# Expert-layer bias term summed on GpSimd instead of multiplied on TensorE

## The diff under test

The transposes of the weights and the ten bias products on TensorE are gone, with VectorE's two copies of the transposed weights. A DMA at the start of the stage spreads all eight rows of `b2` over 125 partitions. Once the weights are known, GpSimd multiplies each expert's row by that expert's weight for all five tiles at once and adds the products up: eight multiplications and seven additions, each of 125x1280. They use the memory of `xln` and `dev`, which nothing reads any more by then. VectorE adds the sum to the accumulator at the same place as before, out of SBUF in place of PSUM.

```diff
--- before.py
+++ after.py
@@ -628,7 +628,6 @@
         gate_b = sb(whole, "gate_b", [TP, 2, NE])
         wg_sb = sb(whole, "wg_sb", [P, KF, NE])
         b1_sb = sb(whole, "b1_sb", [NE * KH, P])
-        b2_sb = sb(whole, "b2_sb", [NE, F])
         (n_in,) = sems(whole, "n_in")
         raw_in = sems(whole, "raw_in0", "raw_in1")
         w1e_hi, w1e_lo, w2e_hi, w2e_lo = sems(whole, "w1e_hi", "w1e_lo", "w2e_hi", "w2e_lo")
@@ -675,7 +674,6 @@
                         sp.dma_start(gate_b[:, n, :], spread(v, NE)).then_inc(n_in, 16)
                     sp.dma_start(wg_sb[:], Wg.rearrange("(k p) e -> p k e", p=P)).then_inc(n_in, 16)
                     sp.dma_start(b1_sb[:], b1.rearrange("e (m p) -> (e m) p", p=P)).then_inc(n_in, 16)
-                    sp.dma_start(b2_sb[:], b2).then_inc(n_in, 16)
 
                 @block.gpsimd
                 def _(pool):
@@ -876,7 +874,8 @@
             expert_id = sb(s, "expert_id", [TP, NT, NE])
             rt = sb(s, "rt", [TP, 5, NT, NE])
             rs1 = sb(s, "rs1", [TP, 8, NT])
-            wT = sb(s, "wT", [NE, NT, TP])
+            b2_bc = sb(s, "b2_bc", [TP, NE, F])
+            bias_sum, bias_term = xln, dev
             b1e = [sb(s, f"b1e{b}", [P, KH]) for b in range(2)]
             hid = [sb(s, f"hid{b}", [P, 314]) for b in range(4)]
             hT_hl = [[sb(s, f"hT{b}_{n}", [P, KH, NPAD], F32R) for n in ("hi", "lo")] for b in range(2)]
@@ -893,15 +892,14 @@
             p_xnT = [bank[:, 0:KF * TP].rearrange("p (k n) -> p k n", k=KF)
                      for bank in (p_h[0], p_h[1], p_h[2], p_b, p_y01[0])]
             p_b1T = p_y01[1][:, 0:NE * KH]
-            b2_bank = (p_a, p_b, p_h[0])
             p_log = p_b[0:TP, 0:NT * NE].rearrange("p (t e) -> p t e", t=NT)
-            (ids2_ok, chain2, aggT_psum, bn_done, var_ok, std3_ok, scale_ok, shift_ok, yT_ok, back_psum, joined, eps_ok, std4_ok, x1_ok, ln_done, xn_ok, xnT_psum, xnT_hi, xnT_lo, log_psum, log_ok, exp_ok, weight_ok, wT_psum, wT_ok,
-             b1_psum, b1T_ok, b2_psum, b2_ok, pad_ok, h_psum, hid_ok, h_split, y_psum, y_added, out_in,
+            (ids2_ok, chain2, aggT_psum, bn_done, var_ok, std3_ok, scale_ok, shift_ok, yT_ok, back_psum, joined, eps_ok, std4_ok, x1_ok, ln_done, xn_ok, xnT_psum, xnT_hi, xnT_lo, log_psum, log_ok, exp_ok, weight_ok, b2_in, b2_term,
+             b1_psum, b1T_ok, b2_sum, b2_ok, pad_ok, h_psum, hid_ok, h_split, y_psum, y_added, out_in,
              bias_ok, xnT_ok) = sems(
                 s, "ids2_ok", "chain2", "aggT_psum", "bn_done", "var_ok", "std3_ok", "scale_ok", "shift_ok",
                 "yT_ok", "back_psum", "joined", "eps_ok", "std4_ok", "x1_ok",
                 "ln_done", "xn_ok", "xnT_psum", "xnT_hi_s", "xnT_lo_s", "log_psum",
-                "log_ok", "exp_ok", "weight_ok", "wT_psum", "wT_ok", "b1_psum", "b1T_ok", "b2_psum",
+                "log_ok", "exp_ok", "weight_ok", "b2_in", "b2_term", "b1_psum", "b1T_ok", "b2_sum",
                 "b2_ok", "pad_ok", "h_psum", "hid_ok", "h_split", "y_psum", "y_added", "out_in", "bias_ok",
                 "xnT_ok")
             logit, pick1, pick2, pen, rest = (rt[:, n] for n in range(5))
@@ -924,6 +922,7 @@
 
                 @block.sync
                 def _(sp):
+                    sp.dma_start(b2_bc[:], b2.rearrange("(a e) f -> a e f", a=1).broadcast_to((TP, NE, F))).then_inc(b2_in, 16)
                     with sp.Fori(1, NE // 2) as i:
                         for b in range(2):
                             e = 2 * i + b
@@ -948,6 +947,20 @@
                         cols = slice(t * TP, (t + 1) * TP)
                         nc.gpsimd.tensor_tensor(xnT[:, :, cols], xnT_hl[0][:, :, cols], xnT_hl[1][:, :, cols],
                                                 ALU.add).then_inc(xnT_ok, 1)
+
+                    def bias_of(e):
+                        chosen = weight[:, :, e:e + 1].broadcast_to((TP, NT, F))
+                        rows = b2_bc[:, e:e + 1, :].broadcast_to((TP, NT, F))
+                        return chosen, rows
+
+                    pool.wait_ge(b2_in, 16)
+                    pool.wait_ge(weight_ok, 1)
+                    nc.gpsimd.tensor_tensor(bias_sum[:], *bias_of(0), ALU.mult).then_inc(b2_sum, 1)
+                    for e in range(1, NE):
+                        pool.wait_ge(b2_sum, e)
+                        nc.gpsimd.tensor_tensor(bias_term[:], *bias_of(e), ALU.mult).then_inc(b2_term, 1)
+                        pool.wait_ge(b2_term, e)
+                        nc.gpsimd.tensor_tensor(bias_sum[:], bias_sum[:], bias_term[:], ALU.add).then_inc(b2_sum, 1)
 
                 @block.scalar
                 def _(act):
@@ -1154,7 +1167,7 @@
 
                     dve.wait_ge(log_psum, 1)
                     dve.wait_ge(ids2_ok, 1)
-                    dve.wait_ge(n_in, 16 * 5)
+                    dve.wait_ge(n_in, 16 * 4)
                     then(nc.vector.tensor_tensor(logit, p_log, over_nodes(gate_b[:, 0, :]), ALU.add))
                     then(nc.vector.tensor_tensor(logit, logit, over_nodes(gate_b[:, 1, :]), ALU.add))
                     pick(logit, top1, id1, pick1)
@@ -1176,10 +1189,6 @@
                     add(0, 0, early, first=True)
                     split1(1, 0)
                     add(0, 0, late, first=True)
-                    dve.wait_ge(wT_psum, 1)
-                    nc.vector.tensor_copy(wT[:, 0:4, :], p_a[0:NE, 0:4 * TP].rearrange(
-                        "e (t n) -> e t n", t=4)).then_inc(wT_ok, 1)
-                    nc.vector.tensor_copy(wT[:, 4, :], p_b[0:NE, 0:TP]).then_inc(wT_ok, 1)
                     with dve.Fori(1, NE // 2 - 1) as i:
                         hidden_lo(i, 0)
                         add(i - 1, 1, early)
@@ -1202,10 +1211,10 @@
                     add(NE // 2 - 1, 0, late)
                     before = NT * (NE - 1)
                     for t in range(NT):
-                        dve.wait_ge(b2_psum, 1 + (t + 1) // 5)
+                        dve.wait_ge(b2_sum, NE)
                         dve.wait_ge(y_added, before)
-                        bank = b2_bank[t // 2][0:TP, (t % 2) * F:(t % 2 + 1) * F]
-                        nc.vector.tensor_tensor(acc[:, t, :], bank, acc[:, t, :], ALU.add).then_inc(b2_ok, 1)
+                        nc.vector.tensor_tensor(acc[:, t, :], bias_sum[:, t, :], acc[:, t, :],
+                                                ALU.add).then_inc(b2_ok, 1)
                     dve.wait_ge(b2_ok, NT)
                     add(NE // 2 - 1, 1)
 
@@ -1219,7 +1228,7 @@
                     for k in range(KF):
                         nc.tensor.transpose(p_aggT[k][1], agg[:, 4, k * P:(k + 1) * P],
                                             ident[0:TP, 0:TP]).then_inc(aggT_psum, 1)
-                    pe.wait_ge(n_in, 16 * 5)
+                    pe.wait_ge(n_in, 16 * 4)
                     nc.tensor.transpose(p_b1T, b1_sb[:], ident[0:NE * KH, 0:NE * KH]).then_inc(b1_psum, 1)
                     for t in range(NT):
                         pe.wait_ge(yT_ok, KF * (1 + (t >= ND) + (t >= 4)))
@@ -1286,25 +1295,11 @@
                     last.then_inc(log_psum, 1)
                     first_product(0, 1)
                     second_product(0, 0, first=True)
-                    pe.wait_ge(weight_ok, 1)
-                    pe.wait_ge(b1T_ok, 1)
-                    for t in range(NT):
-                        to = p_a[0:NE, t * TP:(t + 1) * TP] if t < 4 else p_b[0:NE, 0:TP]
-                        last = nc.tensor.transpose(to, weight[:, t, :], ident[0:TP, 0:TP])
-                    last.then_inc(wT_psum, 1)
                     with pe.Fori(1, NE // 2) as i:
                         first_product(i, 0)
                         second_product(i - 1, 1)
                         first_product(i, 1)
                         second_product(i, 0)
-                    pe.wait_ge(wT_ok, 2)
-                    for t in range(NT):
-                        if t == 4:
-                            pe.wait_ge(h_split, NH * NE)
-                        bank = b2_bank[t // 2][0:TP, (t % 2) * F:(t % 2 + 1) * F]
-                        last = nc.tensor.matmul(bank, wT[:, t, :], b2_sb[:], start=True, stop=True)
-                        if t >= 3:
-                            last.then_inc(b2_psum, 1)
                     second_product(NE // 2 - 1, 1)
```

## The program it belongs to

```python
gate_logits = x_flat @ Wg + bg + bias
topk_vals, topk_idx = jax.lax.top_k(gate_logits, TOP_K)
topk_w = jax.nn.softmax(topk_vals, axis=-1)
combine = (jax.nn.one_hot(topk_idx, NUM_EXPERTS, dtype=x.dtype) * topk_w[..., None]).sum(axis=1)
h = jax.nn.relu(jnp.einsum('td,edh->teh', x_flat, W1) + b1)
y = jnp.einsum('teh,ehd->ted', h, W2) + b2
out = jnp.einsum('ted,te->td', y, combine)
```

## Where the time went without the edit

| | |
|---|---|
| time, median of 3 | 829.3 us (828.62 to 832.5) |
| the profiled execution's span | 829.7 us |
| TensorE busy | 786.0 us (95%) |
| VectorE busy | 516.8 us (62%) |
| ScalarE busy | 453.4 us (55%) |
| GpSimd busy | 450.2 us (54%) |

### Profiler output for the unedited kernel

One profiled execution on the slowest core, in us unless ns is written; L12 is line 12 of the kernel. 1 busy time (PEld: TensorE's weight loads), 2 busy tenths in 40 slices (PEclk: granted clock), 3 DMA queues, 4 the chain that ended last, 5 costly groups with the idle time before them and its releaser, 6 DMA issues. The chain is left out here.

```text
span 829.7 us, 14468 instructions
## 1 busy us (share of the span) xinstructions
PE 786.0 (95%) x4537; PEld 679.9 (82%) x4538; DVE 516.8 (62%) x887; ACT 453.4 (55%) x800; POOL 450.2 (54%) x381
## 2 busy tenths in 40 slices
PE   4879999999999999999999999999999985999998
PEld 3658888888888888888888878888888874899998
DVE  3346666566665566566656457778788866655563
ACT  2425555545454555444555467776766674747570
POOL 1377777777777777777777135555445460200000
PEclk9889999999999999999999989999999995999999
DMA  6689999999999999999999866666655532012101
GB/s 178 201 252 334 350 327 338 316 339 345 335 326 342 332 326 326 329 345 335 332 333 332 321 228 224 234 219 221 218 202 204 203 128 101 1 28 101 51 25 32
DMA packets 66430, 201.47 MB, mean 243 GB/s; under 512 B 9826, under 2 KB 17554, under 8 KB 66402
## 3 DMA queue, kind: packets, MB, share of 16 engines
q1 hardware_dynamic: 40266, 118.12, 40.2%
q0 software_dynamic: 25024, 81.94, 29.7%
q10 hardware_dynamic: 1112, 1.06, 0.5%
HBM read 155.93 MB, written 45.14 MB: 242 GB/s over the span
## 5 line engine op out<-in xcount | busy, mean ns | idle before, releaser
L119 POOL DMA_INDIRECT pre<-table_dst,idx x157 | 173.9, 1107 | 49.4 <-issue 47.5
L436 POOL DMA_INDIRECT from_src<-table_src,idx x157 | 156.8, 999 | 51.8 <-issue 46.9
L355 POOL TENSOR_TENSOR hvT_lo<-hv,hvT_hi 128x1024 fp32r<-128x1024 f32 x40 | 99.3, 2484 | 115.0 <-ACT hvT_hi L350 115.0
L567 PE MATMUL p_h<-eaT_hi,w_hi 128*128 128x512 f32 (+1 forms) x320 | 137.2, 429 | 1.7 <-DVE eaT_lo L492 1.7
L516 DVE TENSOR_TENSOR pre<-pre,from_src 128x512 f32<-128x512 f32 (+1 forms) x157 | 99.2, 693 | 46.8 <-DMA from_src<-table_src,idx 46.6
L567 PE MATMUL p_h<-eaT_lo,w_hi 128*128 128x512 f32 (+1 forms) x320 | 126.8, 396 | 0.0
L567 PE MATMUL p_h<-eaT_hi,w_lo 128*128 128x512 f32 (+1 forms) x320 | 126.4, 395 | 0.0
L530 DVE TENSOR_TENSOR h_lo<-h_full,h_hi 128x512 fp32r<-128x512 f32 (+1 forms) x80 | 54.4, 680 | 100.2 <-ACT h_full L471 100.0
L576 PEld LDWEIGHTS p_h<-ident,pre 128*128 128x128 f32 x628 | 79.7, 142 | 27.8 <-DVE pre L516 7.0
L576 PE MATMUL p_h<-ident,pre 128*128 128x128 f32 x628 | 96.0, 276 | 5.9 <-DVE pre L516 5.8
L470 ACT ACTIVATE h_hi<-p_h 128x512 fp32r<-128x512 f32 (+1 forms) x80 | 47.1, 588 | 96.1 <-PE p_h L576 96.1
(11 more groups left out here) (217 smaller groups left out, 1698.2 us busy)
## 6 DMA issues: line engine op xcount, KB each, us to landing
h_val<-hv_st SPq DMA_DIRECT2D x40, 512.0 KB, 4.6
z_gate<-zg_st SPq DMA_DIRECT2D x40, 512.0 KB, 7.8
hv<-h_val SPq DMA_DIRECT2D x40, 512.0 KB, 4.4
gate<-z_gate SPq DMA_DIRECT2D x40, 512.0 KB, 3.3
ea<-in_edge_attr_dram SPq DMA_DIRECT2D x39, 512.0 KB, 7.2
raw<-in_L_ffn_W_dram SPq DMA_DIRECT2D x16, 512.0 KB, 4.6
pre<-table_dst,idx POOLq DMA_INDIRECT x157, 6.4
from_src<-table_src,idx POOLq DMA_INDIRECT x157, 6.7
```

Of the source, the lines that this page charges most:

```text
L119: pool.indirect_dma_start(pre[b][0:n, t, :], None, table_dst, bass.IndirectOffsetOnAxis(ap=idx[b][0:n, t:t + 1], axis=0)).then_inc(got_dst ...
L355: nc.gpsimd.tensor_tensor(hvT_hl[b % 2][1][:], hv[b][:], hvT_hl[b % 2][0][:], ALU.subtract).then_inc(hv_lo, 1)
L436: pool.indirect_dma_start(from_src[b][0:n, t, :], None, table_src, bass.IndirectOffsetOnAxis(ap=idx[b][0:n, T + t:T + t + 1], axis=0)).the ...
L567: nc.tensor.matmul(p_h1[c][:, 0:w], w1_hl[wp][:, k, c * P:(c + 1) * P], eaT_hl[b % 2][dp][:, k, 0:w], start=n == 0, stop=False)
```

## Measured

New time over old: 1.0173, so slower.

The changed kernel took 845.4 us, median of 4 (844.68 to 847.3), against 830.9 us for the kernel before. The ratio is 1.0173, with a 95% interval of 1.0146 to 1.020: slower by 1.7%, or 14.4 us of 829.3. The whole interval lies above 1, so the change makes the kernel slower, by somewhat less than 2%.

A forecast was written before the change was run, and what follows sets the result against it. It took TensorE to bound the expert stage, about 14 us an expert. A delay of 25 us from held-up VectorE splits, less 4.2 us of removal, gave 829.3 + 21 = 850 us, range 834 to 862.

The forecast's parts named there:

- TensorE bounds the stage and the removal is worth 4.2 us: Expert stage: TensorE busy throughout, about 14 us an expert; dropping its transposes and bias products saves 4.2 us.
- A split waits for the end of the pass, and one gets through per pass: VectorE operations with both sources in SBUF, such as hT_lo splits, wait for GpSimd's pass to end; one per pass assumed.
- expert 2's eight splits: VectorE's hT_lo splits of expert 2, beside GpSimd's passes: 28 us instead of 7, a delay of +21 us.
- A pass of 3.05 us, and 3.55 us for a pass and a split: GpSimd's 125x1280 pass, scaled by size from 2.40 us for 128x1024: 3.05 us; with one VectorE split about 3.55 us.
- The steps around those splits: Rest of expert 2 +3 us, two splits of expert 3 +4 us, TensorE working ahead by about 3 us.
- from there to expert 3's first split: The rest of expert 2 after its eight splits: +3 us of delay.
- expert 3's splits, up to expert 4's first: Two of expert 3's splits held up by GpSimd's passes: +4 us of delay.
- what TensorE works ahead: TensorE's lead over VectorE in the expert stage, taken off the delay: about 3 us.
- The strongest way to the other side: Single 0.49 us splits slip between GpSimd's passes, leaving the removal alone: 825.1 us; chance of faster 0.09.

## Review

### Why the prediction was right in direction and mechanism and too high in size

**The main cause.** GpSimd's passes (the fifteen multiplications and additions of 125x1280) hold up VectorE's splits, the subtractions that make the low halves of the hidden layer, and TensorE waits for the accumulates that stand behind them. The changed kernel took 845.4 us, 1.7% more than the kernel before. Without the passes (the weighted sum of `b2` left out, all else of the change in place) it took 826.1 us, 0.6% under the kernel before, which took 832.9 us beside it. With the passes kept and the hidden layer's splits reading one source from PSUM, it took 829.3 us, 0.5% under the kernel before, and those splits fell from 2.68 to 0.48 us. The weight splits of that same kernel still had both sources in SBUF and still took up to 3.6 us instead of 1.22 us. So it is the two SBUF sources of the split, beside a pass of GpSimd that reads SBUF as well; a pass that does not read SBUF was not tried. The Trainium skill states this in "SBUF — State Buffer", section "Who interferes with whom": a VectorE instruction with two SBUF inputs contends with a GpSimd instruction that reads SBUF, and as the ports they share are an exclusive lock, the one issued later blocks. The traces agree, here with 1.08 us from the end of a pass to the end of a 1.22 us split that was issued during it.

**TensorE bounds the stage and the removal is worth 4.2 us: right.** With the passes gone, the stretch from the moment the routing weights are written to the end took 101.02 us instead of 105.25 us. The forecast's sum was 0.5 us of transposes, 2.4 us of bias products, 1.6 us because the last tiles behind them ran in part at half the clock, less a stall of 0.3 us for VectorE's five adds. The granted clock stayed at 1.00 there once the products were gone, the stretch from the last accumulate of expert 6 to the last of expert 7 went from 11.15 to 7.49 us, and this part survives in the changed kernel.

**A split waits for the end of the pass, and one gets through per pass: right.** Eight splits took 21.41 us with passes of 1280 columns, 12.44 us with 640 and 7.11 us with 256, for the same sums, and eight passes of 1280 columns ended while expert 2's eight splits ran. The kernel took 845.4, 841.7 and 826.7 us, in ratios to the kernel before 1.017, 1.012 and 0.994. A share of bandwidth by total work would have left the first and the last alike.

**A pass of 3.05 us, and 3.55 us for a pass and a split: too high.** This is the step that failed in size. The pass was scaled from a subtraction of 1024 columns that takes 2.40 us, which gives 3.0 us. Free of VectorE, the additions took 2.96 us, nearly as scaled, but the multiplications only 2.34 us: 2.63 us on the mean of the fifteen. And the split was added on top, although it hardly costs the next pass anything: with a waiting split served in between, a multiplication took 2.45 us and an addition 3.00 us, and passes started 2.81 us apart. As the first of the eight splits began 1.06 us before a pass ended, and not at its start, the eight took 21.41 us, 2.68 us each. Before it was 6.4 us, so expert 2's splits took 15 us more, not 21.

**The steps around those splits: in part too high, in part left out.** Here is the delay since the routing weights were written, on VectorE's timeline, without the 0.5 us that the removed transposes give back:

| step | forecast, us | measured, us |
|---|---|---|
| up to expert 2's first split | none | +2.1 |
| expert 2's eight splits | +21 | +15.0 |
| from there to expert 3's first split | +3 | +1.9 |
| expert 3's splits, up to expert 4's first | +4 | +0.2 |
| what TensorE works ahead | -3 | inside the steps above |
| sum | +25 | +19.2 |

The forecast had nothing for the splits of expert 1 that were still to come when the passes began: two of them took 3.0 us, and TensorE waited 1.5 us behind them and 0.2 us behind a weight split. Expert 3 was hardly touched, as the passes had ended at 768.1 us, only 2.9 us after its splits began. Working ahead saved less than 3 us: the 15.0 us of expert 2's splits came out as a wait of 14.1 us, so about 0.9 us by these two numbers, an estimate. So errors of both signs are in the sum, and its closeness is in part luck. Less the gain at the end of the kernel (11.15 to 7.49 us) the loss is 15.1 us in the profiles, and 14.4 us by the ratio of the times, against the 21 us forecast.

**The clock was left out.** During TensorE's wait of 14.1 us the granted clock went from 1.00, the level of 2.4 GHz, to 0.50, the level of 1.2 GHz. The first 13 matmuls behind the wait went out every 0.21 us instead of every 0.12 us, which cost about 1.3 us. It is part of the measured loss (in the table it lies within the 1.9 us, beside two weight splits of 2.56 and 2.71 us instead of 1.22 us); the forecast had no term for it.

**The strongest way to the other side, no hold-up because short splits slip in between the passes, 825.1 us:** it did not happen with passes of 1280 columns. The removal alone, as the kernel without the passes shows it, came close to that time (826.1 us, or 5 us under the kernel before by the ratio, where 4.2 us had been forecast).

### What to carry to other kernels

Work moved to an idle GpSimd isn't free for VectorE: look in the trace of the kernel at hand for a VectorE operation with two SBUF sources that begins during a GpSimd operation, and see how long it takes. If they must run side by side, cut GpSimd's work to passes no longer than the pace of the operations that it holds up: here a split comes every 0.84 us. In fifteen passes the change cost 1.7%, in thirty passes 1.2%, and in seventy-five it gained 0.6%, as much as with no passes at all. Or let one source of VectorE's operation come from PSUM: with the fifteen long passes kept, that gained 0.5%.

### What was not expected of the hardware

- A VectorE operation of 0.49 us that is served between two GpSimd passes lengthens the next pass by about 0.04 to 0.14 us only (3.00 against 2.96 us and 2.45 against 2.34 us with 1280 columns, 1.70 against 1.56 us with 640, 0.86 against 0.73 us with 256), but one of 1.22 us lengthens it by 0.84 us (3.80 against 2.96 us).
- On GpSimd a multiplication of 125x1280 whose two sources repeat values took 2.34 us, an addition of the same size with two full sources 2.96 us. Whether the repeated sources or the operation make the difference was not tried.
